# A causal mask of 128x128 squares in place of a mask over the whole score bank

## The chip, the core and the metric

The kernel runs on one core of a Trainium2 chip. The metric is the device time in microseconds of one execution of the whole program; lower is better. The engines are named as the profile names them: PE is TensorE (matmuls), PEld its weight loads, DVE is VectorE, ACT is ScalarE, POOL is GpSimd, SP is SyncE.

## The reference, cut to what matters

One transformer layer on 8 sequences of 512 tokens with 256 channels. First comes causal attention with 16 query heads of 16 channels that share one key head and one value head, then a mixture of 8 experts with two chosen per token. What the change touches is the attention's masked softmax:

```python
att = jnp.einsum('bhqd,bkd->bhqk', q, k) / jnp.sqrt(jnp.float32(D))
causal = jnp.tril(jnp.ones((T, T), dtype=bool))
att = jnp.where(causal[None, None], att, jnp.float32(-jnp.inf))
att = jax.nn.softmax(att, axis=-1)
out = jnp.einsum('bhqk,bkd->bhqd', att, v)
```

Around it stand two layer norms, the projections, the residuals, and the experts: `h = gelu(x W1 + b1)`, `y = h W2 + b2`, weighted by the softmax over the two best router scores.

## The kernel before, in words

The program has two parts. The first is the attention, which goes through the 8 sequences in steps (`step`, line 1397, with `steps`, line 331, unrolling the first and the last ones around a loop). The second gathers tokens by expert and runs 71 blocks of 128 tokens through the experts (`body`, line 1519). The change is in the first part alone.

The attention computes the scores twice. The first time (`scores_bank`, line 1277) they stand with queries on the partitions, and DVE takes each row's maximum out of them (`maxima`, line 837). The second time (`soft_bank`, line 1310) they stand transposed, keys on the partitions, and 4 rows of the stationary operand carry the maxima so that the matmul subtracts them. ACT exponentiates a bank of 512 columns (`exp_bank`, line 626) and `pv` (line 1330) multiplies it with the values.

In step s all of this is interleaved by hand in one order of instructions on PE: the transposed scores of sequence s, the plain scores of sequence s+1, the output projection, second layer norm and router of sequence s-1. A step has four groups `g` of 10 transposed banks `k`, 40 banks in all, so there are 320 in the 8 steps. Each holds 512 columns, and since a tile of keys needs only the queries from its own tile on, they are packed:

- banks 0 to 3 of a group: one head's key tile 0, 512 columns, whose diagonal square is at column 0;
- banks 4 to 7: key tile 1 of a head (384 columns, diagonal at 0) and its key tile 3 (128 columns, diagonal at 384);
- banks 8 and 9: key tile 2 of two heads (256 columns each, diagonals at 0 and 256).

Every bank is opened by a matmul of the bf16 identity with a constant of 512 columns (line 1319): it writes -1e38 into the upper half of the diagonal squares and 0 elsewhere, and the scores are then added with `start=False`. These two banks T0 and T1 alternate, so bank n waits until the exponentials of bank n-2 are done (the wait on `exps`, line 1313). In the order of PE the bank then stands before the plain scores of the next sequence (lines 1289 and 1291), which need DVE to have read the bank that they take (the wait on `s_max`, line 1285).

The plain scores show a second form of mask: there line 1289 computes the scores of a head over 128 to 512 columns, and line 1291 adds a 128x128 square on the diagonal alone. Each matmul loads its own stationary operand first, as a row of its own under PEld. Steps 1 to 6 have work of three sequences in them; step 0 has no sequence before it, and step 7 has no sequence after it and so no plain scores.

Of the kernel before, what the change touches and what calls it, by code (L numbers as in the profile page):

```python
# [35 lines left out]
P = 128  # L36
B, T, D = 8, 512, 256
# [37 lines left out]
CB_ID, CB_U, CB_ONE, CB_S, CB_T, CB_END = 0, 128, 256, 384, 384 + 7 * P, 384 + 14 * P  # L75
# [47 lines left out]
def layer(nc, x, Wq, bq, Wk, bk, Wv, bv, Wo, bo, W1, b1, W2, b2, Wr, br, const, constb, rope, out):  # L123
# [4 lines left out]
    with ExitStack() as ctx:  # L128
# [3 lines left out]
        def sb(name, shape, dt=F32, stack=ctx):  # L132
            return stack.enter_context(nc.sbuf_tensor(name, shape, dt))
# [11 lines left out]
        cstb = sb("cstb", [P, CB_END], BF16)  # L145
        ident = cst[:, C_ID:C_ID + P]
        identb = cstb[:, CB_ID:CB_ID + P]
# [82 lines left out]
        le, start = (prob[:, i, 0:MAX_BLOCKS * n].rearrange("p (t e) -> p t e", e=n)  # L230
                     for i, n in enumerate((E - 1, E - 2)))
# [993 lines left out]
        def _(pe):  # L1225
# [77 lines left out]
            def soft_part(par, bank, at, h, kt):  # L1303

                w = T - P * kt
                return pe.matmul(bank[:, at:at + w], KK[par][h % 2][:, P * kt:P * kt + P],  # L1306
                                 QQ[par][:, h // 2, P * kt:T], start=False, stop=True,
                                 skip_group_check=True)

            def soft_bank(s, par, g, k):  # L1310
                n = T_BANKS * g + k
                if not (isinstance(s, int) and s == 0 and n < 2):
                    pe.wait_ge(exps, GROUPS * T_BANKS * s + n - 1)
                bank = TT[k % 2]
                at = CB_T if 4 <= k < 8 else CB_T + 3 * P
                mask = cstb[:, at:at + T]
                if k >= 8:
                    mask = cstb[:, at:at + 2 * P].unsqueeze(1).broadcast_to([P, 2, 2 * P])
                pe.matmul(bank[:, :], identb, mask, start=True, stop=True)  # L1319
                if k < 4:  # L1320
                    last = soft_part(par, bank, 0, 4 * g + k, 0)
                elif k < 8:
                    soft_part(par, bank, 0, 4 * g + k - 4, 1)
                    last = soft_part(par, bank, 3 * P, 4 * g + k - 4, 3)
                else:
                    soft_part(par, bank, 0, 4 * g + 2 * (k - 8), 2)
                    last = soft_part(par, bank, 2 * P, 4 * g + 2 * (k - 8) + 1, 2)
                last.then_inc(t_full, 1)
# [68 lines left out]
            def step(s, par, a, d, _):  # L1397
# [15 lines left out]
                for g in range(GROUPS):  # L1413
                    for k in range(T_BANKS):
                        if a and (g, k) == (0, 1):
                            project(s + 1, 2)
                        if d and (g, k) in ((0, 2), (0, 3), (0, 5), (0, 6)):
                            heads_rows(s - 1, (2, 3, 5, 6).index(k), before)
                        if d and (g, k) in ((0, 8), (0, 9)):
                            heads_back(s - 1, k - 8)  # L1420
                        if d and (g, k) in ((1, 1), (1, 2)):
                            output(s - 1, k - 1)
                        if d and (g, k) in ((2, 1), (2, 2)):
                            xT_of(1, s - 1, k - 1)
                        if d and (g, k) == (2, 5):
                            router(s - 1)
                        if d and (g, k) == (3, 3):
                            ranks(s - 1)
                        if g and k in (0, 4, 8):
                            pv(s, par, g - 1, k // 4)  # L1430
                        soft_bank(s, par, g, k)
                        if a:
                            for n in banks_of(g, k):
                                scores_bank(s + 1, 1 - par, n)
# [117 lines left out]
```

## Time and profile before

| | us |
|---|---|
| median of 3 runs | 1198.85 (1198.70 to 1201.46) |
| the profiled execution | 1201.34 |
| its span, first to last instruction | 1199.6 |
| PE busy | 1033.9 (86%) |
| DVE busy | 770.4 (64%) |
| ACT busy | 497.9 (42%) |
| granted TensorE clock, mean | 0.951 of full |

Busy times overlap, so they do not add up to the span. The attention runs from about 77 us to 626 us of the span, one step every 73 to 77 us, except for the last, which takes 50 us. Then come the routing tables to about 690 us, and the experts to the end. PE's matmuls are pipelined: a matmul's duration in a row holds its passage through the array, and two that follow each other overlap. What one of them costs is the distance from the end of the one before to its own end. All times in a view are counted from the span's start.

### The profile page before, as it was taken

Reading aid. Unit: us, or ns where it says so; the run is one execution under the profiler, and the core shown is the slowest. Engines: PE = TensorE matmul, PEld = TensorE weight load, DVE = VectorE, ACT = ScalarE, POOL = GpSimd, SP = SyncE. Lnnn points to the kernel's source line nnn. Section 1 sums busy time; section 2 is a strip of 40 time slices with the busy share of each in tenths; the row PEclk is TensorE's granted clock in tenths of the full one; section 3 lists DMA queues with packets and bytes.
Section 4 is the critical chain, followed back from the end, with each engine's and each line's share of the span. In section 5 each row is a group of like instructions: output and inputs, shape, how many; then the busy total and the mean of one; then the engine's idle time right before and its main releaser. Section 6 shows DMA issues by size and latency. Waiting matters only on the chain.

```text
span 1199.6 us, 24365 instructions
## 1 busy us (share of the span) xinstructions
PE 1033.9 (86%) x6849; PEld 801.3 (67%) x6903; DVE 770.4 (64%) x1688; ACT 497.9 (42%) x955; POOL 368.7 (31%) x381
## 2 busy tenths in 40 slices
PE   3779899797898979989883299999999999999996
PEld 1546565564655646566543189898989898898995
DVE  5966766776767777787325275757575757556553
ACT  1034444344343444434450055454445444544542
POOL 3000102103012040210222544545454545454542
PEclk9779999998999999989896599999999999999998
DMA  7241020210202112020001232333232323322211
GB/s 232 53 136 25 22 71 3 53 36 16 77 4 53 36 24 69 4 62 28 21 19 35 86 98 42 73 68 102 39 102 39 101 37 72 74 35 33 42 31 15
DMA packets 51415, 65.02 MB, mean 54 GB/s; under 512 B 10592, under 2 KB 40098, under 8 KB 51092
## 3 DMA queue, kind: packets, MB, share of 16 engines
q1 hardware_dynamic: 35364, 46.30, 12.8%
q0 software_dynamic: 15984, 17.86, 9.2%
q8 instruction: 38, 0.62, 0.3%
q14 instruction: 29, 0.24, 0.1%
HBM read 33.91 MB, written 18.02 MB: 43 GB/s over the span
## 4 chain that ended last, share of the span: by engine, by line
PE 63%; DVE 17%; issue 8%; DMA 4%; ACT 4%; SPq 2%; DVEq 1%; POOL 1%; ACTq 0%; POOLq 0%
PE S L1488 13%; PE PV L1510 7%; PE S L1510 7%; PE S L1289 6%; PE PV L1340 6%; PE T L1306 5%; PE T L1229 4%; DVE nmax L842 3%; PE T L1319 3%; PE M L1229 3%; PE M L1364 2%; PE M L1260 2%; PE S L1291 2%; DMA out<-yrow,slot_now 2%; PE M L1372 1%
## 5 line engine op out<-in xcount | busy, mean ns | idle before, releaser
L632 ACT ACTIVATE prob<-T 128x512 f32<-128x512 f32 x320 | 189.1, 598 | 262.0 <-PE T L1306 260.2
L842 DVE TENSOR_REDUCE nmax<-S 128x1 f32<-128x384 f32 (+3 forms) x352 | 208.7, 635 | 72.1 <-PE S L1291 70.9
L1488 PE MATMUL S<-W,xgT 128*128 x852 | 217.5, 404 | 9.5 <-DVE xgT L1165 8.5
L1289 PE MATMUL S<-KS,Q 128*128 128x384 f32 (+3 forms) x512 | 165.9, 387 | 38.5 <-DMA Q<-qlo 18.7
L1306 PE MATMUL T<-Q,K 128*128 128x384 f32 (+3 forms) x512 | 188.0, 437 | 10.1 <-DMA Q<-mT 10.1
L725 ACT ACTIVATE hTs<-hT 128x512 fp32r<-128x512 f32 x142 | 88.7, 624 | 251.4 <-DVE hT L1193 251.4
L1488 PEld LDWEIGHTS S<-W,xgT 128*128 128x128 f32 x852 | 156.9, 190 | 44.7 <-issue 13.7
L574 POOL DMA_INDIRECT out<-yrow,slot_now x71 | 114.8, 1617 | 168.7 <-DVE yrow L1182 158.1
L1193 DVE TENSOR_TENSOR hT<-T,biasT 128x512 f32<-128x512 f32 x142 | 91.3, 684 | 115.8 <-PE T L1229 115.8
L492 POOL TENSOR_TENSOR rstd<-veps,minus_half 128x4 f32<-128x4 f32 x16 | 16.4, 1027 | 422.6 <-DVE veps L757 422.6
L1289 PEld LDWEIGHTS S<-KS,Q 128*128 128x128 f32 x512 | 105.4, 209 | 49.5 <-issue 27.1
L1201 DVE TENSOR_TENSOR hTs<-hG,hTs 128x512 fp32r<-128x512 f32 x142 | 98.4, 693 | 45.8 <-ACT hG L726 45.8
L1510 PE MATMUL PV<-W,hTs 128*128 x864 | 113.3, 288 | 8.4 <-DVE hTs L1201 8.4
L1291 PE MATMUL S<-cstb 128*128 128x128 bf16 x512 | 119.0, 239 | 0.0
L1510 PEld LDWEIGHTS PV<-W,hTs 128*128 128x128 f32 x864 | 106.5, 191 | 10.3 <-issue 10.3
L1306 PEld LDWEIGHTS T<-Q,K 128*128 128x128 f32 x512 | 102.2, 200 | 12.0 <-issue 3.6
L1510 PE MATMUL S<-W,hTs 128*128 x840 | 108.5, 285 | 1.0 <-DVE hTs L1201 1.0
L1319 PE MATMUL T<-cstb 128*128 128x512 bf16 x267 | 105.5, 395 | 1.7 <-ACT prob L632 1.7
L1510 PEld LDWEIGHTS S<-W,hTs 128*128 128x128 f32 x840 | 101.9, 188 | 1.6 <-issue 1.6
L506 POOL DMA_INDIRECT expert_lists<-entry,pos x64 | 65.7, 1026 | 111.1 <-DVE entry L969 94.1
L1340 PE MATMUL PV<-prob,V 128*32 128x512 f32 (+3 forms) x1024 | 87.1, 441 | 5.3 <-ACT oT L638 5.3
L562 POOL DMA_INDIRECT xg<-xn_rows,tok_now x71 | 72.6, 1023 | 57.5 <-POOL tok_now L559 48.3
(156 smaller groups left out, 1380.1 us busy)
## 6 DMA issues: line engine op xcount, KB each, us to landing
raw<-in_L_ffn_W SPq DMA_DIRECT2D x16, 1024.0 KB, 4.9
Q<-qhi SPq DMA_DIRECT2D x128, 64.0 KB, 2.0
xres<-in_L_attn_x SPq DMA_DIRECT2D x8, 512.0 KB, 4.6
Q<-qlo SPq DMA_DIRECT2D x64, 64.0 KB, 2.0
out<-xres SPq DMA_DIRECT2D x8, 512.0 KB, 2.9
xn_rows<-xh SPq DMA_DIRECT2D x8, 512.0 KB, 2.9
xg<-xn_rows,tok_now POOLq DMA_INDIRECT x71
out<-yrow,slot_now POOLq DMA_INDIRECT x71
```

What stands on the lines that cost most here:

```text
L574: pool.indirect_dma_start(out=out_rows, out_offset=bass.IndirectOffsetOnAxis(ap=slot_now[par][:, 0:1], axis=0), in_=yrow[par][:, :], in_of ...
L632: act.activation(prob[:, k, :], TT[k % 2][:, :], ACT.Exp).then_inc(exps, 1)
L842: dve.tensor_reduce(nmax[:, qt, h:h + nh], S[n % 3][:, 0:nh * w].rearrange("p (h w) -> p h w", h=nh), AX.X, ALU.max, negate=True).then_inc ...
L1193: dve.tensor_tensor(hT[:, 4 * c:4 * c + 4, :], TT[c][:, :].rearrange("p (k n) -> p k n", n=P), biasT[:, bass.ds(KF * e + 4 * c, 4)].unsque ...
L1201: dve.tensor_tensor(hTs[1][:, part, :], hG[:, part, :], hTs[0][:, part, :].bitcast(F32), ALU.subtract).then_inc(h_lo, 1)
L1289: pe.matmul(S[n % 3][:, w * i:w * i + w], QQ[par][:, h // 2, P * qt:P * qt + P], KS[h % 2][:, 0:w], start=True, stop=True)
L1291: last = pe.matmul(S[n % 3][:, w * i + P * qt:w * i + w], identb, cstb[:, CB_S + 3 * P:CB_S + 4 * P], start=False, stop=True, skip_group_c ...
L1306: return pe.matmul(bank[:, at:at + w], KK[par][h % 2][:, P * kt:P * kt + P], QQ[par][:, h // 2, P * kt:T], start=False, stop=True, skip_gr ...
L1319: pe.matmul(bank[:, :], identb, mask, start=True, stop=True)
L1340: last = pe.matmul(PV[32 * j:32 * j + 32, P * kt:T], Va[par][:, kt, :], prob[:, slot, at:at + T - P * kt], start=(kt == 0), stop=(kt == 2) ...
L1488: last = pe.matmul(S[c][:, :], xgT[par][rows][:, P * k:P * k + P], Wf[:, bass.ds(2 * WE * half + WE * part + F * k + 512 * c, 512)], start ...
L1510: last = pe.matmul(Y[par][:, 0:D], hTs[rows][:, k, :], Wf[:, bass.ds(2 * WE * half + WE * part + HALF + D * k, D)], start=(k == 0 and n == ...
```

## The change

The matmul that opens a bank covers the diagonal squares alone: one of 128 columns in banks 0 to 3, and two in banks 4 to 9, each with its own load of the identity. The first has `start=True`. The columns outside the squares are not written by a mask; there the matmul of the scores, still with `start=False`, is the first to write, and overwrites.

```diff
                 bank = TT[k % 2]
-                at = CB_T if 4 <= k < 8 else CB_T + 3 * P
-                mask = cstb[:, at:at + T]
-                if k >= 8:
-                    mask = cstb[:, at:at + 2 * P].unsqueeze(1).broadcast_to([P, 2, 2 * P])
-                pe.matmul(bank[:, :], identb, mask, start=True, stop=True)
+                diagonals = ((0,), (0, 3 * P), (0, 2 * P))[k // 4]
+                for lo in diagonals:
+                    pe.matmul(bank[:, lo:lo + P], identb, cstb[:, CB_T:CB_T + P], start=(lo == 0), stop=False,
+                              skip_group_check=True)
                 if k < 4:
                     last = soft_part(par, bank, 0, 4 * g + k, 0)
                 elif k < 8:
```

## Rows read from the trace of the kernel before

**Rows 1.** The page: busy time and share of the span of each engine.

```profile
PE 1033.9 (86%) x6849; PEld 801.3 (67%) x6903; DVE 770.4 (64%) x1688; ACT 497.9 (42%) x955; POOL 368.7 (31%) x381
```

**Rows 2.** Busy time by stretch, one step: length, PE, PEld, DVE, ACT, POOL, clock, DMA.

```profile
379.70:387.30 7.60, 7.59 (x41) 5.12 (x42) 3.20 (x6) 1.84 (x4) 0.00 (x0) 1.00 0.40 97
393.90:415.40 21.50, 21.47 (x167) 14.86 (x170) 16.07 (x39) 10.09 (x18) 0.47 (x1) 1.00 0.11 36
415.40:422.40 7.00, 6.25 (x48) 3.87 (x48) 6.44 (x25) 3.07 (x7) 0.45 (x1) 1.00 0.00 0
```

**Rows 3.** DVE in order of time: start, duration, line, in brackets idle before and releaser.

```profile
118.34 2.06 DVE L842 TENSOR_REDUCE nmax<-S 128x4 f32<-128x512 f32 x3 [1.46 <-PE S L1291]
...
387.37 0.69 DVE L842 TENSOR_REDUCE nmax<-S 128x1 f32<-128x512 f32 x1 [1.82 <-PE S L1291]
...
408.88 0.56 DVE L842 TENSOR_REDUCE nmax<-S 128x1 f32<-128x384 f32 x1 [1.65 <-PE S L1291]
409.62 1.02 DVE L842 TENSOR_REDUCE nmax<-S 128x1 f32<-128x384 f32 x2 [0.18 <-PE S L1291]
```

**Rows 4.** Groups of instructions of line 1319, shapes apart: count, busy, mean ns, idle.

```profile
L1319 PE MATMUL T<-cstb 128*128 128x512 bf16 x267 | 105.5, 395 | 1.7 <-ACT prob L632 1.7
...
L1319 PEld LDWEIGHTS T<-cstb 128*128 128x128 bf16 x320 | 32.4, 101 | 59.3 <-ACT prob L632 26.4 <-issue 24.0 <-DMA Q<-mT 7.4
```

**Rows 5.** PE in order of time, 396 to 403: start, duration, line, shape.

```profile
396.81 0.23 PE L1291 MATMUL S<-cstb 128*128 128x128 bf16 x1
396.88 0.38 PE L1319 MATMUL T<-cstb 128*128 128x512 bf16 x1
396.90 0.59 PE L1306 MATMUL T<-Q,K 128*128 128x256 f32 x2
...
400.25 0.38 PE L1319 MATMUL T<-cstb 128*128 128x512 bf16 x1
400.28 0.58 PE L1306 MATMUL T<-Q,K 128*128 128x512 f32 x1
...
400.94 0.23 PE L1291 MATMUL S<-cstb 128*128 128x128 bf16 x1
400.98 0.48 PE L1289 MATMUL S<-KS,Q 128*128 128x512 f32 x1
...
402.51 0.23 PE L1291 MATMUL S<-cstb 128*128 128x128 bf16 x1
402.55 0.30 PE L1289 MATMUL S<-KS,Q 128*128 128x128 f32 x1
```

**Rows 6.** PE in order of time, at 418: two bf16 matmuls with different stationary operands.

```profile
418.03 0.19 PE L1379 MATMUL M<-maskb,cstb 128*128 128x32 bf16 x1 [0.21 <-DVE gex L939]
418.07 0.18 PE L1381 MATMUL M<-cumb,cstb 128*128 128x32 bf16 x1
```

**Rows 7.** Chain of waits in step 0, at half clock: start, us, what.

```profile
85.80 0.21 PE S L1289
86.02 0.13 PE S L1291
...
86.84 0.43 PE T L1319
```

**Rows 8.** Chain of waits in the last step.

```profile
598.37 0.61 ACT prob L632
...
599.02 0.39 PE T L1319
```

**Rows 9.** Busy time by stretch around the low clock of one step; columns as in rows 2.

```profile
360.90:374.30 13.40, 8.23 (x42) 5.37 (x41) 12.71 (x23) 5.88 (x10) 5.52 (x4) 1.00 0.15 34
374.40:377.80 3.40, 3.40 (x18) 3.14 (x17) 3.23 (x8) 0.35 (x1) 0.00 (x0) 0.50 0.34 81
377.80:387.20 9.40, 9.10 (x54) 6.32 (x54) 5.03 (x10) 3.16 (x7) 0.00 (x0) 1.00 0.35 84
```

## The prediction

> **What bounds the kernel now.** I read the page's engine lines first: PE is busy 86% of the span, DVE 64%, ACT 42% [rows 1]. The share is an average over different parts, so the next views are the stretches of one steady step of the attention and the chain of waits through it. Three kinds of stretch alternate. From 430 to 453, and from 356 to 379 one step before, DVE is back to back with the rotation and splitting of the next sequence's heads (12.71 of 13.40 us busy in one such piece [rows 9]); PE's transposed banks run beside that and have time to spare. From 379.7 to 387.3 and from 393.9 to about 409.6 PE is the bound: 7.59 of 7.60 and 21.47 of 21.50 us busy, while DVE is busy for 3.20 and 16.07 [rows 2]. After that DVE has no idle time any more until the step's end: the last idle times that end with a matmul's release are 1.65 us at 408.88 and 0.18 us at 409.62 [rows 3], and from 415.4 on DVE is busy 6.44 of 7.00 us [rows 2]. So a faster PE is worth something only ahead of 409.6, where each maximum waits for its scores. This pattern repeats in the 6 steady steps; step 0 has its last such wait at 118.34 [rows 3], and in step 7, without plain scores, PE alternates with ACT's exponentials [rows 8]. Everything after 626 us is outside the change.
>
> **What is removed.** 320 banks each have one opening matmul of 512 columns (the trace has 320 weight loads and 267 of the matmuls' records, so some are missing [rows 4]). Its price is the distance of ends. The square before it ends at 396.81 + 0.23 = 397.04 and it ends at 396.88 + 0.38 = 397.26, so 0.22 us [rows 5]. Its mean duration of 395 ns [rows 4] is not what it costs, since it overlaps its neighbours.
>
> **What is added.** Per bank one or two matmuls of 128 columns. No such bank stands in the trace, but the plain scores have the same form, a bf16 square between fp32r matmuls. A quarter of 0.22 is 0.055 us for a square. The point where I expect part of the gain to go is the weight load of the scores behind it. Today the load of the keys hides under 0.22 us of mask: the scores of 512 columns end 400.86 - 400.63 = 0.23 us after the mask [rows 5]. Behind a square of 128 columns the same 512 columns take 401.46 - 401.17 = 0.29 us [rows 5]. Likewise 128 columns behind a square take 402.85 - 402.74 = 0.11 us [rows 5], twice the 0.055 that they stream. So 0.06 us of the load stick out behind a square, whatever the width.
>
> The second part of a bank pays nothing now (two of 256 columns together take 397.49 - 397.26 = 0.23 us, loads included [rows 5]) and keeps its cover, since the part ahead of it is unchanged.
>
> The second square of banks 4 to 9 has an identity load of its own. The nearest row is a pair of bf16 matmuls of 32 columns with different stationary operands: their ends are 418.25 - 418.22 = 0.03 us apart [rows 6], so a bf16 load of 128 columns takes at most 0.03 us there and hides under a square. From above it is bounded by the fp32r load, 0.06 us exposed [rows 5]; from below by nothing exposed, and a gain is excluded, since a load does not shorten the stream ahead of it. I take 0.
>
> The Trainium skill (TensorE: Matmul & The Clock Gate, section "LDWEIGHTS (loading the stationary operand)") puts a weight load at its columns over 1.2 GHz, 107 ns for 128 columns. By that, the second identity load would stick out by about 0.05 us and the two-square banks would gain nothing, which makes the total gain an estimated 7.3 us. The trace has 0.03 us for a bf16 pair, so I go by the row.
>
> **Price of one bank.** One square (banks 0 to 3): -0.22 + 0.055 + 0.06 = -0.105 us. Two squares (banks 4 to 9): -0.22 + 0.11 + 0.06 = -0.05 us, or +0.01 with the upper bound. At half clock the square costs 0.13 us and 128 columns behind it 0.21 us, the mask of 512 costs 0.43 us [rows 7]; with 0.11 as a quarter of 0.43 and 0.10 of load exposed, one square gives -0.22 and two -0.11 us.
>
> **What of it lies on the path.** I count the banks in the chain of waits.
> - Six steady steps: ahead of 387.37 three one-square banks (of group 1). From 393.9 to 409.6 four one-square banks and six two-square ones, as in the pair at 396.88 and 400.25 [rows 5]. 7 x 0.105 + 6 x 0.05 = 1.04 us, six times: 6.2 us.
> - Step 0, from 85 to 118 us: nine one-square and twelve two-square banks at full clock, 0.95 + 0.60, and two two-square ones at half clock, 0.2: 1.75 us.
> - Step 7, from 580 to 622 us: four one-square banks and one two-square bank at half clock, 0.88 + 0.11; five two-square banks beside the transposes, 0.25; then ten and eleven that the chain shows between exponentials, 1.05 + 0.55. Where PE waited for an exponential the mask shows as 0.39 us [rows 8], start of the pipeline included, and loses the same 0.165. Banks whose exponential is the later of a pair are hidden behind 0.61 us of ACT [rows 8] and count nothing. 2.85 us.
>
> Sum: 10.8 us. If all 320 banks counted at full clock it would be 128 x 0.105 + 192 x 0.05 = 23 us, which is the outer bound. The cover that takes the rest is DVE: after 409.6 about nine banks per step, and in the front of a step some sixteen, run beside its work. DVE has to come 1.0 us earlier in each step for the sum to hold, and it can: three of its waits for scores in a step are 1.82, 1.65 and 0.18 us [rows 3].
>
> No DMA, no wait and no queue is moved. The wait on the exponentials stays ahead of the first identity load; what stands behind it on PE is as before. 192 loads and 192 matmuls are added to PE's instruction stream; a load and a matmul follow each other in 0.03 us at [rows 6], so issuing them is no bound that a row shows.
>
> The profiled execution took 1201.34 us for a span of 1199.6, and is 2.5 us above the median of 1198.85. Taken from its own time the sum gives 1190.5; taken from the median, as the result will be, 1188.0 us. That is the forecast; its own range, with banks miscounted by a third either way, is 1184.5 to 1191.5.
>
> **Rivals.**
> 1. *Another engine ends the wait anyway.* PE's gain in the steady steps is taken by DVE, or by ACT's exponentials, which alternate over two banks. For it: DVE is busy 16.07 of 21.50 us even in PE's best stretch [rows 2], and the 0.18 us wait at 409.62 [rows 3] is near a tie. Against: waits of 1.65 and 1.82 us just before, far more than 0.3 to 1.0 us of shift. If it holds, the steady steps give 0 to 0.3 us each, step 0 0.5 and step 7 1.0, in all about 2.5 us: 1196.5.
> 2. *The identity load sticks out.* Two-square banks at +0.01 us: the steady steps give 6 x (0.735 - 0.06) = 4.05, step 0 0.8 and step 7 1.8. Gain 6.7 us: 1192.2.
> 3. *The clock falls further (the other side).* In the front of a step PE is busy 8.23 of 13.40 us, and then 3.4 us are granted at half clock, 1.2 instead of 2.4 GHz, while DVE still bounds the step; from 377.8 it is full again [rows 9]. In that front stand banks 0 to 9 of group 0, whose masks take 10 x 0.22 = 2.2 us there and would take 0.9. If the half clock lasts into the PE-bound stretch from 379.7 on, 3.4 us of it cost 1.7 us, as PE is busy 9.10 of 9.40 there [rows 9]. Once per step in 7 steps that is 11.9 us, which eats the gain: 1200. Twice per step, 23.8 us: 1212. The point where it turns to slower by over 0.3% is an added 14.4 us, about eight and a half such stretches. For it: the half clock does come after the stretch in which PE has least to do. Against: PE's share falls only from 0.61 to about 0.52, and the first 1.9 us of a longer one would still lie under DVE's work. The Trainium skill (same page, section "Part 1: The HAM clock gate (the "warmup" mystery)") says that the slow clock is the default and that activity releases it, which is the direction of this rival; the trace agrees that the low stretch follows the less busy one.
> 4. *The change does not do what it says*: if the two squares were built as one matmul or an identity load were left out, the time would be that of the forecast within 1 us, so it has no number of its own.
>
> **How the numbers follow.** Forecast 0.62 (1188.0), rival 2 0.10 (1192.2), rival 1 0.17 (1196.5), rival 3 0.11 (1200 and above, more than half of it over 1202.5). A measurement of this kernel can tell 0.3%, 3.6 us, from no change. Faster by more than that: forecast, rival 2 and the better fifth of rival 1, 0.75. Within 0.3%: the rest of rival 1 and the milder part of rival 3, 0.17. Slower: 0.08. The range starts at 1183, a gain of 16 us in which part of the banks beside DVE counts too, and ends at 1197.5, which takes in rival 2 and most of rival 1.
>
> **What would show it.** In the profile after, the opening squares should end 0.05 to 0.07 us after what stands before them, the second square 0.05 after the first, and scores of 512, 384 and 256 columns behind a square 0.29, 0.23 and 0.17 us after it. PE's granted clock should be low for the same stretches of a step. The steady steps should be about 1 us shorter each, step 0 by 1.75 and step 7 by 2.85 us, and everything behind 626 us should only shift. DVE's waits for scores in a step should shrink by about the same 1 us. Wrong would be: second squares 0.11 us apart (rival 2), steps as long as before with shorter waits of DVE to nothing (rival 1), or more or longer stretches at half clock (rival 3).

## The result and the profile after

The changed kernel takes 0.9943 of the time of the kernel before, 95% interval 0.993 to 0.9955: 5.4 to 8.4 us are won, and 10.8 were forecast. Its median over 20 runs is 1194.72 us (1192.19 to 1202.93), that of the kernel before, also over 20 runs, 1202.22 us. The three runs known when the prediction was made had a median of 1198.85, at the low end of the kernel's own spread of 1198.7 to 1206.2. So the forecast time of 1188.0 is 6.7 us too low; part of that is the low start, and the gain itself is smaller by about 4 us. The direction was right and the size was not.

The page of the kernel after, against [rows 1]: the engine lines, and the granted clock in 40 slices of the span.

```profile
span 1196.7 us, 24802 instructions
PE 1026.5 (86%) x7094; PEld 798.3 (67%) x7095; DVE 769.9 (64%) x1688; ACT 497.6 (42%) x955; POOL 370.1 (31%) x381
PEclk9779989999799999989886599999999999999998
```

PE's busy time falls by 7.4 us only, though the masks stream 98,304 columns less. A busy time is not an amount of work: at half clock the same matmul is busy for longer (in the kernel before, the mask of 512 columns costs 0.22 us at full clock and 0.43 at half). The mean granted clock went from 0.951 to 0.935.

**The prices of the masks came out as forecast.** PE in order of time in the kernel after, start and duration first; these answer to [rows 5].

```profile
399.73 0.61 PE L1229 MATMUL M<-cst,xh 128*128 128x128 f32 x4
400.17 0.22 PE L1317 MATMUL T<-cstb 128*128 128x128 bf16 x1
400.20 0.48 PE L1306 MATMUL T<-Q,K 128*128 128x512 f32 x1
...
404.53 0.28 PE L1317 MATMUL T<-cstb 128*128 128x128 bf16 x2
404.62 0.48 PE L1306 MATMUL T<-Q,K 128*128 128x384 f32 x2
```

The square ends at 400.39, 0.05 us after the transposes (400.34), where the full mask took 0.22. The scores of 512 columns end at 400.68, 0.29 us after the square, where they took 0.23 behind the full mask. Two squares last 0.28 us where one lasts 0.22, so the second adds 0.06 and its identity load is hidden. The scores of a two-square bank end 0.29 us after the second (405.10 - 404.81). That row holds both parts of the bank, of 384 and 128 columns; behind a full mask two parts together took 0.23 [rows 5], so again 0.06 us of load stick out.

**The clock did not stay.** Busy time by stretch, one row per step, 1 to 7 (length, then PE, PEld, DVE, ACT, POOL busy, granted clock, DMA), of the kernel before:

```profile
131.60:204.20 72.60, 64.73 (x448) 43.47 (x455) 53.70 (x139) 31.30 (x58) 3.59 (x4) 0.98 0.14 38
204.20:279.30 75.10, 64.89 (x447) 43.31 (x453) 55.93 (x139) 31.44 (x58) 12.64 (x12) 0.98 0.14 37
279.30:356.10 76.80, 66.39 (x448) 43.38 (x456) 54.20 (x139) 31.35 (x57) 12.41 (x12) 0.96 0.14 37
356.10:430.20 74.10, 65.25 (x449) 43.63 (x457) 55.78 (x139) 31.45 (x58) 12.69 (x12) 0.98 0.14 38
430.20:503.10 72.90, 65.01 (x448) 43.35 (x455) 55.99 (x139) 31.32 (x58) 13.88 (x13) 0.98 0.15 38
503.10:575.50 72.40, 65.64 (x447) 44.13 (x453) 52.80 (x126) 31.35 (x57) 11.53 (x11) 0.95 0.14 38
575.50:625.80 50.30, 42.07 (x293) 26.86 (x298) 13.09 (x55) 26.46 (x49) 10.39 (x11) 0.93 0.08 24
```

The same of the kernel after:

```profile
128.40:202.90 74.50, 66.80 (x480) 45.19 (x480) 54.10 (x139) 31.26 (x58) 3.49 (x4) 0.91 0.14 37
202.90:275.90 73.00, 62.94 (x478) 41.82 (x477) 55.81 (x139) 31.22 (x58) 13.58 (x12) 0.98 0.15 39
275.90:356.50 80.60, 68.26 (x479) 45.92 (x480) 54.29 (x139) 31.24 (x57) 12.30 (x12) 0.89 0.13 35
356.50:429.40 72.90, 63.05 (x479) 42.00 (x480) 55.66 (x139) 31.26 (x57) 12.59 (x12) 0.98 0.14 38
429.40:501.10 71.70, 62.43 (x479) 42.02 (x480) 55.87 (x139) 31.23 (x57) 13.94 (x12) 0.98 0.15 39
501.10:572.20 71.10, 64.16 (x478) 43.90 (x478) 52.72 (x126) 31.21 (x57) 11.32 (x11) 0.93 0.15 39
572.20:622.80 50.60, 43.26 (x322) 27.46 (x322) 13.08 (x55) 26.60 (x49) 10.78 (x12) 0.83 0.08 24
```

Steps 4 and 5, at 0.98 before and after, are 1.2 us shorter each: the forecast had 1.04. Step 2, at 0.98 in both as well, is 2.1 shorter. Step 6 is 1.3 shorter even with 0.93 against 0.95. But step 1 is 1.9 us longer at 0.91 against 0.98, step 3 is 3.8 us longer at 0.89 against 0.96, and step 7, which should be 2.85 shorter, is 0.3 longer at 0.83 against 0.93. Step 0 ends 3.2 us earlier (1.75 were forecast). From there to the end of step 7 the kernel before takes 494.2 us and the kernel after 494.4, where the forecast had 9.05 us less; in that time the clock is at half for 34 us before and for 68 us after. What follows step 7 only shifts, 573.8 and 573.9 us.

Stretches of step 3 around its half clock, kernel after, columns as above:

```profile
311.80:318.20 6.40, 5.11 (x48) 3.40 (x47) 5.72 (x15) 2.71 (x5) 0.41 (x1) 1.00 0.12 40
314.90:318.20 3.30, 2.01 (x18) 1.57 (x16) 2.96 (x9) 1.31 (x3) 0.41 (x1) 1.00 0.23 77
318.30:325.10 6.80, 6.71 (x33) 4.67 (x33) 4.97 (x12) 2.25 (x4) 0.53 (x1) 0.50 0.32 110
325.20:340.00 14.80, 14.80 (x132) 10.53 (x135) 9.53 (x21) 7.12 (x13) 0.00 (x0) 1.00 0.00 1
```

The same place of the step in the kernel before:

```profile
313.50:319.90 6.40, 5.05 (x44) 3.46 (x43) 5.75 (x16) 2.60 (x5) 0.52 (x1) 1.00 0.15 50
316.60:319.90 3.30, 1.95 (x18) 1.63 (x16) 2.96 (x9) 1.36 (x3) 0.52 (x1) 1.00 0.26 89
320.00:340.00 20.00, 20.00 (x157) 13.71 (x159) 14.66 (x34) 9.56 (x17) 0.42 (x1) 1.00 0.11 37
```

This is the middle of a step, where PE waits for DVE. After, 6.8 us at 1.2 GHz begin as that wait ends, and they fall on work that PE bounds (6.71 of 6.80 busy). Before, the clock stays at 2.4 GHz. PE's busy time ahead of this point does not tell the two kernels apart: 5.05 of 6.40 us before and 5.11 of 6.40 after, 1.95 and 2.01 in the last 3.30 us. What differs is that the masks in it stream a quarter or a half of their columns. So these rows show where added half clock falls, and not what brings it; that is left to the experiments. Half clock that begins more than 30 us into one of steps 1 to 6 occurs twice in this profile, in steps 1 and 3, and nowhere in that of the kernel before.

The spread of the 20 runs says the same: the fastest, 1192.19 us, had a mean clock of 0.942, the slowest, 1202.93 us, one of 0.925, so 6.3 us for each 0.01; a line through all 20 gives 6.2. That is how time and clock go together within one kernel. Between kernels it is only an estimate, since the mean does not say whether the half clock falls on work that PE bounds.

### The profile page after: what moved, and what is told of

It reads as the page before. It is cut to its first block, busy times and chain, and to the rows that moved or that the text cites. A ratio compares the mean times of both kernels' runs of the same rounds, so it can differ in the third digit from the quotient of the medians.

```text
span 1196.7 us, 24802 instructions
## 1 busy us (share of the span) xinstructions
PE 1026.5 (86%) x7094; PEld 798.3 (67%) x7095; DVE 769.9 (64%) x1688; ACT 497.6 (42%) x955; POOL 370.1 (31%) x381
## 4 chain that ended last, share of the span: by engine, by line
PE 59%; DVE 20%; issue 9%; DMA 4%; ACT 4%; SPq 1%; DVEq 1%; POOL 1%; ACTq 0%; POOLq 0%
PE S L1487 13%; PE PV L1509 7%; PE S L1509 7%; DVE nmax L842 5%; PE S L1289 5%; PE PV L1339 5%; PE T L1306 4%; PE T L1229 4%; PE M L1229 3%; PE M L1363 2%; DMA out<-yrow,slot_now 2%; PE M L1260 2%; PE T L1317 2%; PE S L1291 2%; DVE st L750 1%
## 5 line engine op out<-in xcount | busy, mean ns | idle before, releaser
L1289 PE MATMUL S<-KS,Q 128*128 128x384 f32 (+3 forms) x512 | 171.2, 397 | 37.1 <-DMA Q<-qlo 17.2
L1306 PE MATMUL T<-Q,K 128*128 128x384 f32 (+3 forms) x512 | 161.0, 380 | 0.0
L1289 PEld LDWEIGHTS S<-KS,Q 128*128 128x128 f32 x512 | 109.1, 216 | 46.6 <-issue 25.2
L1317 PE MATMUL T<-cstb 128*128 128x128 bf16 x512 | 85.9, 231 | 10.3 <-DMA Q<-mT 8.6
L1339 PE MATMUL PV<-prob,V 128*32 128x512 f32 (+3 forms) x1024 | 89.8, 452 | 5.1 <-ACT oT L638 5.0
L1306 PEld LDWEIGHTS T<-Q,K 128*128 128x128 f32 x512 | 89.6, 207 | 5.7 <-issue 3.6
```

Source lines behind the costliest of these rows:

```text
L1289: pe.matmul(S[n % 3][:, w * i:w * i + w], QQ[par][:, h // 2, P * qt:P * qt + P], KS[h % 2][:, 0:w], start=True, stop=True)
L1317: pe.matmul(bank[:, lo:lo + P], identb, cstb[:, CB_T:CB_T + P], start=(lo == 0), stop=False, skip_group_check=True)
L1339: last = pe.matmul(PV[32 * j:32 * j + 32, P * kt:T], Va[par][:, kt, :], prob[:, slot, at:at + T - P * kt], start=(kt == 0), stop=(kt == 2) ...
```

## The experiments

Two theories. C, the clock: the shorter masks win the forecast on the path, and what is missing was given back to stretches at half clock. D, the path: the banks on the path were counted too high, and the clock costs nothing. Fifteen tests ran, of thirteen new kernels, of the changed kernel again and of one of the thirteen a second time, each against the kernel before on the same chip. All that are built on the changed kernel differ from it in the opening masks alone. "Beside" below means the 14 banks per step that run beside DVE's work: `g == 0 or (g == 1 and 3 <= k <= 6)`.

| kernel | masks | ratio to before | 95% interval | mean clock of its runs |
|---|---|---|---|---|
| the change | squares everywhere | 0.9943 | 0.9930 to 0.9955 | 0.938 |
| after_again | the same | 0.9947 | 0.9928 to 0.9966 | 0.938 |
| full_beside | full mask beside, squares elsewhere | 0.9891 | 0.9860 to 0.9923 | 0.949 |
| full_beside_again | the same | 0.9914 | 0.9895 to 0.9932 | 0.950 |
| squares_beside_only | squares beside, full elsewhere | 0.9993 | 0.9979 to 1.0006 | 0.944 |
| twice_beside | full mask written twice beside | 0.9894 | 0.9876 to 0.9913 | 0.958 |
| g0_full | full in group 0 only | 0.9937 | 0.9918 to 0.9956 | 0.944 |
| mid_full | full in banks 3 to 6 of group 1 only | 0.9936 | 0.9913 to 0.9959 | 0.940 |
| path_only | full beside, and after DVE's last wait | 0.9943 | 0.9921 to 0.9964 | 0.945 |
| full_but_last | full_beside, squares in all of step 7 | 0.9906 | 0.9884 to 0.9927 | 0.947 |
| before_twice | the kernel before, mask twice beside | 0.9991 | 0.9976 to 1.0005 | 0.959 |
| twice_but_last | twice_beside, squares in all of step 7 | 0.9881 | 0.9861 to 0.9900 | 0.958 |
| one_matmul | two squares by one matmul | 0.9873 | 0.9852 to 0.9895 | 0.943 |
| one_twice_but_last | twice_but_last and one_matmul | 0.9868 | 0.9850 to 0.9886 | 0.958 |
| one_full_but_last | full_but_last and one_matmul | 0.9911 | 0.9893 to 0.9930 | 0.946 |
| covered | one_matmul, 256 columns in every bank | 0.9917 | 0.9898 to 0.9936 | 0.940 |

The kernel before had a mean clock of 0.950 over its 17 runs on the chip of the first four.

**The changed kernel again, as a control.**

> The changed kernel once more, on the chip of the next three, so that they can be compared with it. Both theories: 0.993 to 0.9955 of the kernel before, with a mean granted clock of about 0.94 against 0.95 for the kernel before. Theory C (the clock): the shorter masks win the forecast 10.8 us where the clock is the same, and about 4 us are lost to added stretches at half clock. Theory D (the path): the clock costs nothing here, and some 4 us of the 10.8 were never on the path, because DVE or ACT is next.

0.9947, and 0.938 in the clock. The result stands.

**Full masks where they cost nothing.**

```diff
-for lo in diagonals: ...                                            # the squares, in every bank
+if g == 0 or (g == 1 and 3 <= k <= 6):
+    pe.matmul(bank[:, :], identb, mask, start=True, stop=True)      # the mask of before
+else:
+    for lo in ((0,), (0, 3 * P), (0, 2 * P))[k // 4]:
+        pe.matmul(bank[:, lo:lo + P], ...)                          # the squares
```

> The full 512-column mask stays in the banks that run beside DVE's work (group 0, and banks 3 to 6 of group 1, 14 of 40 per step), squares in the other 26. Theory C: the granted clock returns to that of the kernel before (about 0.95), and what stays is the gain on the path less group 0 in steps 0 and 7: 10.8 - 1.2 = 9.6 us, so 0.992, faster than the changed kernel by 2 to 3 us. Theory D: the clock has no part in it; 1.2 us slower than the changed kernel, 0.995 to 0.996.

0.9891 with the clock back at 0.949. Its interval, up to 0.9923, lies under that of the changed kernel on the same chip, from 0.9928 on. Giving PE more to do beside DVE made the kernel faster by some 7 us. D expected it slower, and falls for this part. Steps 1, 2, 4 and 7 of its profile:

```profile
129.30:201.50 72.20, 63.34 (x468) 41.97 (x471) 53.50 (x139) 31.17 (x58) 3.44 (x4) 0.98 0.14 38
201.50:276.70 75.20, 65.67 (x467) 43.58 (x468) 55.94 (x139) 31.39 (x58) 13.63 (x12) 0.93 0.14 37
354.30:427.20 72.90, 63.54 (x468) 42.35 (x471) 55.67 (x139) 31.27 (x57) 12.58 (x12) 0.98 0.14 38
570.00:615.20 45.20, 37.71 (x311) 24.62 (x313) 13.08 (x55) 26.16 (x49) 10.52 (x11) 1.00 0.08 26
```

Step 4 is as long as in the kernel after, at the same clock: the full masks cost nothing there. The steps differ where the clock does, steps 1 and 7 to the good (72.2 against 74.5 us, 45.2 against 50.6) and step 2 to the bad (75.2 against 73.0). There is no half clock later than 30 us into any of steps 1 to 6; the changed kernel's second profile, that of after_again, has it in steps 1, 3 and 4. The same kernel a second time. The expectation speaks of another chip; it ran on the same one, some two hours later:

> full_beside on another chip, to narrow its interval and to stand beside the others of this call. Theory C: 0.988 to 0.992 and a mean clock of 0.947 to 0.951; the changed kernel had 0.9938 or so on the chips so far.

0.9914 at a clock of 0.950, some 3.5 us under the changed kernel's 0.9943. Between the two, this kernel gains about 12 us over the kernel before at the same clock; the price list gave 9.6.

**The mirror image.**

> The mirror image: squares only in the 14 banks per step that run beside DVE's work, the full mask in the 26 on the path. Theory C: 1.2 us won in step 7 and step 0, some 4 us lost to the clock: 1.001 to 1.004 of the kernel before, slower, with a mean clock of 0.935 to 0.945. Theory D: clock as before, 0.999.

0.9993: not measurably different from before, as D had it, and lower than C's 1.001 to 1.004. Its clock did fall, to 0.944, so some loss and the small gain in steps 0 and 7 may cancel; the kernel can't tell. What its trace settles is the path: steps 4 and 6 take 74.0 and 72.4 us, as long as before, at the same clock of 0.98 and 0.95. The squares beside DVE's work earn nothing there.

```profile
355.80:429.80 74.00, 64.67 (x458) 43.04 (x464) 55.78 (x139) 31.34 (x57) 12.58 (x12) 0.98 0.14 38
504.40:576.80 72.40, 64.63 (x457) 43.73 (x462) 52.77 (x126) 31.30 (x58) 11.54 (x11) 0.95 0.14 39
```

**Useless work beside DVE.**

> As full_beside, but each of the 14 full masks per step is written twice, the second time over the first with start=True, which changes nothing but PE's activity and adds 0.22 us of PE time per bank beside DVE's work. Theory C: the mean clock is at or above that of the kernel before (0.95 to 0.965); group 0 in step 7 and the banks before 387 us of each step may cost 2 to 3 us on the path: 0.990 to 0.995. Theory D: no clock effect, so only the added work shows, 0.997 to 1.000.

0.9894 and 0.958: PE does more than in full_beside and the kernel is as fast. In the middle of step 4 PE waits 0.57 us for DVE, where the kernels before and after have 1.43 and 1.48, and in the trace steps 2, 4 and 5 have no stretch at half clock at all. Rows of steps 4, 5 and 7 of this kernel:

```profile
349.30:422.20 72.90, 64.88 (x482) 42.49 (x485) 55.66 (x139) 31.51 (x57) 12.59 (x12) 1.00 0.14 38
422.20:493.90 71.70, 64.46 (x482) 42.42 (x485) 55.87 (x139) 31.56 (x58) 13.90 (x12) 1.00 0.15 39
565.00:615.60 50.60, 43.27 (x325) 27.63 (x327) 13.09 (x55) 26.89 (x50) 10.52 (x11) 0.93 0.08 24
```

Steps 4 and 5 take 72.9 and 71.7 us, exactly as in the kernel after at a clock of 0.98. So the 3.4 us of half clock that these steps had at their front, 18 to 20 us into them, cost nothing; DVE bounds the step there. What costs is half clock that begins in or reaches into a PE-bound stretch. Step 7 is where the doubled masks lie on the path: 50.6 us at 0.93, against 45.2 in full_beside, whose step 7 had no half clock; the rows don't part the masks' share from the clock's.

The Trainium skill (TensorE: Matmul & The Clock Gate, section "Part 1: The HAM clock gate (the "warmup" mystery)") says that the throttled clock is the default and that activity releases it. This kernel agrees: with added work and nothing else the clock went from 0.949 to 0.958. The control is the same addition to the kernel before:

```diff
-pe.matmul(bank[:, :], identb, mask, start=True, stop=True)
+for _ in range(2 if g == 0 or (g == 1 and 3 <= k <= 6) else 1):
+    pe.matmul(bank[:, :], identb, mask, start=True, stop=True)
```

> The kernel before, with nothing of the change, but the opening mask written twice in the 14 banks per step that run beside DVE's work. It only adds PE work. Theory C: the added activity takes stretches of half clock away, mean clock 0.955 to 0.965 against 0.950, and by the slope within the changed kernel's own runs (6 us per 0.01) that is worth 3 to 6 us, less up to 3 us of added masks in step 7: 0.996 to 1.000. Theory D: no gain from more work; 3 to 6 us slower (0.22 us in each of 14 masks of step 7 and in three or four banks of each other step): 1.0025 to 1.005.

0.959 against 0.949, and 0.9991: within C's range and against D's 1.0025. The added masks cost what the clock returned: in the profiled runs step 7 begins 2.2 us earlier than in the kernel before (573.3 against 575.5) and takes 2.2 us longer (52.5 against 50.3). So PE's activity beside DVE raises the clock, with the change or without it.

**Which stretch beside DVE it is.**

> The full mask in the ten banks of group 0 alone (the front of a step, beside the splitting of the heads), squares in the other 30. Theory C: the stretches of half clock at a step's front go back to those of the kernel before, those in the middle of a step (30 to 40 us after the projection) stay; between the changed kernel (0.9947) and full_beside (0.9891), at 0.990 to 0.993. Theory D, as left after full_beside: where the full masks stand makes no difference to the clock, 0.991 to 0.992 for either of the two kernels.

> The full mask in banks 3 to 6 of group 1 alone, squares in the other 36. Theory C: the half clock in the middle of a step goes, that at its front stays: 0.990 to 0.994, with no stretch at half clock 30 to 40 us after a projection. If the middle is what costs, this one is the better of the two, since its added half clock lay before work that PE bounds.

0.9937 and 0.9936. Each alone gives back no measurable part of the loss. The value for g0_full lies outside both theories' ranges, that for mid_full inside C's 0.990 to 0.994 and outside D's 0.991 to 0.992; the intervals, 0.9918 to 0.9956 and 0.9913 to 0.9959, reach into D's. In the profile of g0_full there is still half clock 39 us after step 2 begins, in that of mid_full one 16 us after step 1 begins, as C had it for each, but mid_full also has one at 39 us in step 4, which C excluded. That one gives a price: the step is 74.5 us long, against 72.9 in the kernel after, which has no half clock there, so 1.5 us for 3.4 us of it. With both filled it is 0.9891 and 0.9914. The runs don't tell the parts of the two.

**Banks after DVE's last wait.**

> As full_beside, and the full mask also in the banks after the last wait of DVE for scores (banks 7 to 9 of group 2 and 0 to 6 of group 3): squares in only 16 of 40 banks per step. By the reading that DVE sets the end of a step from there on, these ten banks earn nothing in steps 1 to 6; they cost in step 7 and a little in step 0, 4 x 0.105 + 6 x 0.05 = 0.7 us each. So 1 to 1.5 us slower than full_beside, 0.990 to 0.991. If they did earn, it is 6 x 0.7 = 4 us slower on top, 0.994.

0.9943, a miss. Its trace has steps 4 and 6 at 73.1 and 71.4 us against 72.9 and 71.1 in full_beside, so the ten banks earn 0.2 to 0.3 us per step, not 0 and not 0.7. That is 1.5 us over the steps and 1.4 in steps 0 and 7; the rest of the distance to full_beside isn't explained by PE's prices. Its clock was 0.945 against 0.949, which by the slope above is 2.5 us, and part of it had nothing to do with the masks: in the profiled run the prologue, where no mask runs, was at 0.80 where the others show 0.87. Its profile also has half clock 35 us into step 1, so the full masks beside DVE's work don't keep it away in every run.

```profile
0.00:77.00 77.00, 47.65 (x178) 29.49 (x180) 54.65 (x119) 8.39 (x14) 14.09 (x10) 0.80 0.43 134
```

**Step 7 with squares alone.**

> As full_beside in steps 0 to 6; in step 7, where no work of DVE covers the masks, squares in all 40 banks. From the prices: step 7 gets 1.2 us shorter than in full_beside, so 0.988, if the clock behaves alike in step 7. Theory C leaves open whether the squares bring back a half clock in step 7, which would cost up to 3 us.

0.9906, no faster than full_beside, where 0.988 was expected. In its profile step 7 takes 49.6 us with 13.7 us at half clock, full_beside's 45.2 with none. Half of it stands at the step's front and the other half came back at 34 us into the step, as feared; together they eat more than the 1.2 us.

> As twice_beside in steps 0 to 6, squares in all 40 banks of step 7. The doubled full mask there costs PE 14 x (0.44 - 0.11) us, of which some 3 us lie on the path: 0.987, the best so far, mean clock 0.955. If the squares bring back the half clock in step 7 at 33 us after its start, which the profiles of the changed kernel show, the two cancel: 0.989 to 0.990.

0.9881 at 0.958, between the two numbers forecast, and by median the joint fastest with what follows.

**The exposed weight load, taken away by width.** The two squares of a bank as one matmul of 256 columns with one identity load (banks 4 to 9 only; the branch that keeps the one square of banks 0 to 3 is left out):

```diff
-for lo in diagonals:
-    pe.matmul(bank[:, lo:lo + P], identb, cstb[:, CB_T:CB_T + P], ...)
+two = bank[:, :].rearrange("p (a w) -> p a w", w=P)
+two = two[:, 0:4:3, :] if k < 8 else two[:, 0:3:2, :]
+pe.matmul(two, identb, cstb[:, CB_T:CB_T + P].unsqueeze(1).broadcast_to([P, 2, P]), start=True, ...)
```

> The changed kernel, but the two squares of banks 4 to 9 are written by one matmul of 256 columns in two pieces, with one load of the identity. From the trace of the changed kernel the second square costs 0.055 us with its load hidden, so the pair and the single matmul of 256 columns (0.11 us) cost the same: 0.993 to 0.9955, like the changed kernel, and the scores behind it stick out by nothing, since the load of the keys hides under 0.11 us of mask instead of 0.055: up to 0.05 us per such bank, 66 of them on the path, 3 us faster at most, 0.991.

PE in order of time in this kernel:

```profile
383.94 0.28 PE L1321 MATMUL T<-cstb 128*128 128x256 bf16 x1
383.98 0.48 PE L1306 MATMUL T<-Q,K 128*128 128x384 f32 x2
```

The scores end 0.24 us after the mask (384.46 - 384.22), as behind the full mask, and not 0.29 as behind two squares. The 0.06 us that stuck out are gone at no cost, since 256 columns stream 0.11 us and the load hides under them. The Trainium skill (TensorE: Matmul & The Clock Gate, section "LDWEIGHTS (loading the stationary operand)") puts a load at its columns over 1.2 GHz, an estimated 107 ns for 128; 0.055 streamed and 0.06 sticking out behind a square, and nothing behind 0.11, agree with it. Two-square banks cost 0.05 us less each, some 66 of them on the path, 3 us; measured are 0.9873, 8 us under the changed kernel. The mean clock, 0.943 against 0.938, would by the slope above be another 3 us. Only four runs stand behind it, and three of them lie at 1186.7 to 1187.0.

> No full masks. Banks 4 to 9 as in one_matmul, and in banks 0 to 3 the square and the 128 zeros beside it, 256 columns. A mask of 256 columns costs 0.11 us and hides the load of the keys; a square costs 0.055 and leaves 0.06 exposed. So the time of PE is the same as in one_matmul, and so is the kernel's, 0.987; with more columns in the same time the clock can only be higher than one_matmul's 0.942, and if it is, 1 to 3 us faster.

```diff
-pe.matmul(bank[:, 0:P], identb, cstb[:, CB_T:CB_T + P], start=True, ...)
+pe.matmul(bank[:, 0:2 * P], identb, mask[:, 0:2 * P], start=True, ...)
```

0.9917 with a clock of 0.940: 3 us under the changed kernel, what the load's price gives, and 5 us over one_matmul, though PE's prices make the two alike, and the added columns did not raise the clock. The clock, 0.940 against 0.943, makes at most 2 of the 5 by the slope. So some 3 us of one_matmul's gain are explained by the load, some 3 perhaps by the clock, and the rest is not; the two kernels never ran side by side.

**Both together.**

> Both findings together: the 14 full masks beside DVE's work written twice in steps 0 to 6, and everywhere else one matmul per bank (a square in banks 0 to 3, two squares as 256 columns in banks 4 to 9). By the prices of the two traces the gains add: twice_but_last had 0.988, and 0.05 us more for each of 6 x 6 + 12 + 17 two-square banks on the path gives another 3.3 us: 0.985, mean clock 0.955. If only one of the two counts, it stays at 0.987 to 0.988.

> As the first, with the 14 full masks written once. 0.986 to 0.988 at a mean clock of 0.945 to 0.95. The difference to the first is what the doubled activity is worth here: theory C 1 to 3 us, theory D less than nothing.

0.9868 and 0.9911, on the same chip and different in nothing but whether the masks beside DVE are written once or twice. The medians are 1186.73 and 1191.38 us, the clocks 0.958 and 0.946. The doubled activity is worth 4 to 5 us here, above C's 1 to 3. The expected 0.985 and 0.986 to 0.988 were both missed: against the same kernels with two separate squares, twice_but_last (0.9881) and full_but_last (0.9906), one matmul per bank gained nothing measurable. So the width of the mask is seen in the trace, and in the time only in one_matmul. The first is the fastest version by ratio, 16 us under the kernel before, but twice_but_last (0.9881) and one_matmul (0.9873) are not measurably slower. Against the changed kernel (from 0.993 on) all three are clearly faster.

## Why the prediction was right or wrong

- *What bounds each stretch.* Right in the main. The alternation of PE and DVE and the last wait at 409.6 hold: squares beside DVE earn nothing (squares_beside_only, steps 4 and 6 as long as before), and the ten banks after the last wait earn 0.2 to 0.3 us per step where none was forecast. The kernel after has the same waits of DVE as [rows 3], 1.71 for 1.82 and 1.60 for 1.65; the one of 0.18 is gone. Over the whole of step 4 DVE is idle for 17.2 us instead of 18.3, the forecast 1 us.

```profile
387.47 0.69 DVE L842 TENSOR_REDUCE nmax<-S 128x1 f32<-128x512 f32 x1 [1.71 <-PE S L1291]
...
408.38 1.72 DVE L842 TENSOR_REDUCE nmax<-S 128x1 f32<-128x384 f32 x3 [1.60 <-PE S L1291]
```

- *Prices of mask, square, exposed load and second load.* Right to 0.01 us each, from the plain scores' squares [rows 5] and the bf16 pair [rows 6]. Rival 2, the identity load that sticks out, is refuted by the pair of squares that last 0.28 us.
- *The sum over the path.* 1.04 us per steady step; 1.2, 1.2 and 2.1 in the three whose clock is equal. Step 2's 2.1 holds some clock: in before_twice, with full masks and no half clock in it, that step takes 74.1 us instead of 75.1, which leaves 1.1. At equal clock full_beside gains about 12 us where the same list gives 9.6. If anything the sum was too low, and where the surplus lies isn't settled.
- *The step that failed: that the clock would be low for the same stretches.* The sum priced the change at an unchanged clock, and the clock was left to an all-or-nothing rival of one or two whole stretches in every step, with a chance of 0.11. It came in part: added half clock in some steps (1, 3, 6 and 7 of the profiled run, 34 us in all), at different places from run to run. Twelve thousandths of mean clock, 0.950 to 0.938, at 6.3 us per 0.01 are 7.6 us. By this estimate the gain at equal clock is 6.9 + 7.6 = 14.5 us, more than forecast, and half of it went back. What should have been a term of the sum, with a half-sized middle, was a tail. The rival's price of 1.7 us per 3.4 in PE-bound work was about right, 1.5 in step 4 of mid_full. Where part of the half clock lies beside DVE it costs less: step 1 of the kernel after had 10.3 us more of it than that of full_beside (13.7 against 3.4 us) and was 2.3 us longer, and over steps 1 to 7 some 9 us of gain went for 34 us of it. What in the shorter masks brings the half clock stays open: neither of g0_full and mid_full alone took it away.
- *Where I looked for it.* [Rows 9] made me watch the front of a step, with its 0.61 of PE busy. The dearer one was the middle, 387 to 394, which I had in hand only as a stretch where DVE bounds. There the half clock falls on PE-bound work at once, without the 1.9 us of cover that the front has.
- *Rival 1, another engine takes the gain.* Ruled out as the cause of what is missing: full_beside keeps DVE's and ACT's work as it is and is faster.
- *The time itself.* 1194.72 lies in the range of 1183 to 1197.5, with the median of before having moved up by 3.4 us as more runs came in. A forecast as a ratio, 0.991, misses the measured 0.9943 by 4 us.

## What to carry to other kernels

Price PE work that is removed beside another engine as a possible loss: it earned nothing here, and with it the clock fell in PE-bound work elsewhere in the step. Shorten matmuls only in the stretches that PE bounds, try keeping or even doubling them where another engine bounds, and check the granted clock stretch by stretch, not its mean. And look at what precedes a matmul with a 4-byte stationary operand: behind 128 columns 0.06 us of its load stuck out here, behind 256 columns none. Merging small matmuls is worth a try where one access pattern reaches both, though only one of three pairs of kernels was measurably faster for it.

## What was not expected of the hardware

- Added PE work that nothing reads made kernels faster or no slower: the mask written twice in 14 banks of a step raised the mean clock by 0.009 to 0.012, and between one_full_but_last and one_twice_but_last it gave 4 to 5 us.
- Half clock at the front of a step can be free: steps 4 and 5 take 72.9 and 71.7 us with 3.4 us of it or without. It isn't always: step 2 of the kernel before, with 3.4 us of it from 20 us on, takes 75.1 us, and 74.1 without it in before_twice.
- The same kernel on the same chip varies with its clock: the changed kernel from 1192.19 us at 0.942 to 1202.93 at 0.925. Differences of 0.3% between versions can't be told from 6 runs; full_beside had 0.9891 and 0.9914.
